# A 12-stage perceiver: in its ninth attention stage, the turn of the next head's row maxima moves one step on, and four PSUM banks change

## The diff under test

Three edits. In `head_steps`, `turn_rows` of the next head follows step 6 and no longer step 5; `best_rows` stays at step 4. In `start_steps`, the four picks come ahead of `best` 0, 2, 4 and 6 (they came ahead of 0, 1, 3 and 5), and the jobs start at 7 (at 6 before). The picks use banks 4 to 7 in place of 2 to 5. No instruction is added or taken away.

```diff
             for u in range(12):
-                if u in (0, 1, 3, 5):
-                    yield "select", (u + 1) // 2, 0
-                if u > 5 and jobs:
+                if u in (0, 2, 4, 6):
+                    yield "select", u // 2, 0
+                if u > 6 and jobs:
                     yield ("job", *jobs.pop(0))
                 yield "best", u // 8, u % 8
...
-                    if s == 5 and n + 1 < 32:
+                    if s == 6 and n + 1 < 32:
                         yield "turn_rows", n + 1, 0
...
         BP9, SR9 = banks.ring((0, 1), (2, 3)), banks.ring((4,), (5,), (6,))
-        PB4 = banks.ring((2,), (3,), (4,), (5,))
+        PB4 = banks.ring((4,), (5,), (6,), (7,))
```

## The computation

```python
q = _split_heads(hidden_states @ q_w.T + q_b)
k = _split_heads(context @ k_w.T + k_b)
v = _split_heads(context @ v_w.T + v_b)
scores = jnp.einsum('bhqd,bhkd->bhqk', q, k) / jnp.sqrt(jnp.float32(HD))
mask = (attention_mask > 0)[:, None, None, :]
scores = jnp.where(mask, -jnp.inf, scores)
probs = jax.nn.softmax(scores, axis=-1)
ctx = jnp.einsum('bhqk,bhkd->bhqd', probs, v)
```

## The kernel as it stood

| | |
|---|---|
| time, median of 3 | 1731.1 us (1727.42 to 1732.73) |
| the profiled execution | 1727.63 us, its span 1725.8 us |
| PE busy in the span | 1568.8 us (91%) |
| DVE / ACT busy in the span | 811.0 (47%) / 621.2 us (36%) |
| first pick of queries (line 1717) to last mix of the stage (line 1767) | 938.28 to 1432.9 us |
| PE busy in 1300 to 1420 us, late heads | 110.62 of 120.00 us |
| DVE busy there | 96.11 us |
| mean granted clock, 940 to 957 us | 0.65 |
| mean granted clock, 1100 to 1420 us | 1.00 |

### Profiler output for the unedited kernel

How to read it: one execution, slowest core, us unless ns; L and a number is a source line. 1 busy time by engine, 2 the same in 40 slices (tenths; PEclk the granted TensorE clock), 3 DMA queues, 4 the chain that set the end, 5 groups by cost and what they waited for, 6 DMA issues and landing times.

```text
span 1725.8 us, 21514 instructions
## 1 busy us (share of the span) xinstructions
PE 1568.8 (91%) x8708; PEld 953.6 (55%) x8708; DVE 811.0 (47%) x1515; ACT 621.2 (36%) x1177; POOL 139.6 (8%) x181
## 2 busy tenths in 40 slices
PE   7998999999999999998898899999999998687698
PEld 3676554454676455685544455554445444544597
DVE  5543430013334334323623566677778873756432
ACT  1222321113333224334313456666666663203111
POOL 0001200001001110001102122102210000000000
PEclk9999999999999999999999899999999999778699
DMA  9033133200024200212132545447654315100050
GB/s 376 13 112 141 60 105 110 73 22 17 28 89 183 63 32 1 77 68 91 66 122 61 100 81 105 85 73 186 170 85 68 57 20 209 49 1 1 1 195 13
DMA packets 40133, 147.04 MB, mean 85 GB/s; under 512 B 6073, under 2 KB 21689, under 8 KB 30777
## 3 DMA queue, kind: packets, MB, share of 16 engines
q1 hardware_dynamic: 40034, 145.67, 29.4%
HBM read 123.08 MB, written 22.56 MB: 84 GB/s over the span
## 4 chain that ended last, share of the span: by engine, by line
PE 83%; DVE 10%; ACT 4%; issue 2%; DMA 1%; SPq 0%; POOL 0%; DVEq 0%; ACTq 0%
PE PS L157 52%; PE PS L1767 7%; PE PS L1744 6%; PE PS L1699 5%; PE PS L559 2%; DVE SM L1784 2%; PE PS L1188 2%; PE PS L1365 1%; PE PS L1198 1%; PE PS L1758 1%; PE PS L2192 1%; PE PS L2128 1%; ACT CT L1411 1%; DVE SM L2224 1%; ACT L261 1%
## 5 line engine op out<-in xcount | busy, mean ns | idle before, releaser
L1784 DVE TENSOR_REDUCE SM<-PS 128x1 f32<-128x1024 f32 x256 | 306.9, 1221 | 136.0 <-PE PS L1699 135.8
L157 PE MATMUL PS<-CN,AR 128*128 128x256 f32 x768 | 180.5, 379 | 0.0
L157 PE MATMUL PS<-CT,HT 128*128 128x512 f32 x384 | 176.5, 594 | 2.0 <-ACT HT L663 2.0
L157 PE MATMUL PS<-HT,AR 128*128 128x512 f32 x328 | 161.2, 645 | 15.7 <-ACT HT L331 10.4
L157 PEld LDWEIGHTS PS<-CN,AR 128*128 128x128 f32 x768 | 143.7, 190 | 43.8 <-issue 28.7
L1699 PE MATMUL PS<-AR 97*128 97x512 bf16 x512 | 154.3, 383 | 7.3 <-ACT AR L1845 4.3
L1851 ACT ACTIVATE AR<-PS 128x512 f32<-128x512 f32 x256 | 134.9, 600 | 64.6 <-PE PS L1744 64.5
L1744 PE MATMUL PS<-AR 99*128 99x256 bf16 x1024 | 155.6, 274 | 1.4 <-ACT AR L1851 0.8
L157 PE MATMUL PS<-AR 128*128 128x512 f32 (+3 forms) x472 | 145.8, 463 | 7.0 <-DVE AR L594 2.5
L1744 PEld LDWEIGHTS PS<-AR 99*128 99x128 bf16 x1024 | 82.2, 97 | 102.5 <-issue 38.0
L157 PEld LDWEIGHTS PS<-HT,AR 128*128 128x128 f32 x328 | 65.2, 206 | 102.9 <-issue 100.1
(11 more groups left out here) (310 smaller groups left out, 1936.7 us busy)
## 6 DMA issues: line engine op xcount, KB each, us to landing
CN<-ctx_n SPq DMA_DIRECT2D x24, 1024.0 KB, 4.8
AR<-k_parts SPq DMA_DIRECT2D x192, 128.0 KB
k_parts<-CN SPq DMA_DIRECT2D x32, 384.0 KB, 6.0
CN<-pack SPq DMA_DIRECT2D x6, 2048.0 KB, 7.3
v_ones<-CN SPq DMA_DIRECT2D x32, 288.0 KB, 3.7
CT<-ctx_t SPq DMA_DIRECT2D x8, 1024.0 KB, 18.9
AR<-pack SPq DMA_DIRECT2D x16, 512.0 KB, 4.0
AR<-pack SPq DMA_DIRECT2D x3, 2048.0 KB, 7.6
```

Of the source, the lines that this page charges most:

```text
L157: last = te.matmul(o, l, r, start=first and k == 0, stop=final and k == n - 1, skip_group_check=True)
L1784: ve.tensor_reduce(MX9[:, n % 2, u // 4, u % 4:u % 4 + 1], PS[:, b:b + 2, :].rearrange("p a b -> p (a b)"), AX, ALU.max).then_inc(*dv.inc( ...
```

## Timing with the edit

The edit saved 1.5% of the run time.

The changed kernel took 1704.6 us (median of 4, 1701.72 to 1706.37) beside 1731.3 us before: 0.985 of the time, 95% interval 0.9825 to 0.9870, so 26.7 us less, with 22.5 to 30.3 us as the interval. The profiled execution has a span of 1699.9 us (1725.8 before).

What follows compares the result with a forecast made beforehand. TensorE was taken to set the pace, running in order and stopping once per head for the split maxima. 1731 - 31 (stop) + 10 (coming back) - 3 (start) = 1707 us, range 1695 to 1719.

Steps and rivals of the forecast that it cites:

- The main cause: In every head TensorE, in order, reaches the transpose of the maxima in step 5 before VectorE has split them.
- The stop is worth 31 us: Transposes moved behind step 6 find the maxima ready; the stop of 1.01 us goes in all 31 turns, about 31 us.
- About 10 us come back: Turned rows take one of three score banks; step 7's second score waits for step 6's second exponential, 10 us in all.
- The estimate of 0.3 us for each head: Step 7's second score waits for step 6's second exponential, ending near 1.5 us; scores start 0.89 us after step 6's.
- a job's own eviction: Where a key or value job stands in step 6, its eviction was to cost some tenths of a us likewise.
- The turned rows are back in time: The turned rows should be back before the next head's first score, with a few tenths to spare.
- A slower kernel: Ring of three gives back more than the stop took; 31 heads lose 0.2 us each, about 1738 us; chance 0.04.
- The start gives about 3 us: Picks free best's banks, spaced about 3.2 us not 5.04; last pick 2.5 us, first job 3 to 4 us earlier.
- the sum: Whole kernel: 1731 - 31 for the stop + 10 coming back - 3 for the start = 1707 us.
- the clause on the clock: At the start, the gain of about 3 us holds if the clock of that stretch does not change.
- the large term: In the heads, TensorE's stop before the transpose of the maxima goes: about 31 us less.
- the two smaller terms: 10 us come back in the heads through the ring of three score banks; about 3 us gained at the start.

## Looking back

### Why the prediction was right

Forecast was 1707 us (1695 to 1719), from 1731; measured was 1704.6 us. The main cause is the one named. In nearly every head TensorE, which runs its instructions in order, reached the transpose of the next head's maxima 1.01 us before VectorE had split them, and idled 30.7 us in 30 stops. One step later the maxima are there: the stops are all gone, the stretch of the heads went from 464.2 to 442.4 us, and with the turn moved one step and nothing else changed the kernel took 1706.8 us against 1731.4, and its heads 441.5 us.

**The stop is worth 31 us.** Right. With the split made one step earlier on VectorE alone, TensorE's order untouched, the heads took 433.6 us, 30.6 us less, and the whole kernel 1701.8 us. So it was lateness by one reduction that cost, not the place of the transposes. The agreement is one of sums: a late head gained 1.16 us for a stop of 1.01 us, and each of six early heads with two jobs 0.66 us, so what a stop is worth in one head is not its own length.

**About 10 us come back, because the turned rows shift the ring of three banks that the scores use.** The mechanism is right, the size a little less. In the changed kernel the weight load for step 7's second scores waits 0.38 us for ScalarE in each late head, and the four score matmuls take 0.88 us in place of 0.60 us. With the row-maximum pass of that step put ahead of those scores, so that ScalarE has the time, the late heads went from 12.23 to 12.00 us and all heads together from 442.4 to 433.0 us. Of these 9.4 us some 1.9 us lie in the first head, where the clocks of the two traces differ, so the order is worth some 7.5 us. The estimate of 0.3 us for each head had some luck: its terms, the exponential's end at 1.5 us against 0.89 + 0.3 + 0.2 us for the scores, left only 0.1 us. As forecast, a job's own eviction costs likewise: in the seven heads with a job in step 6, TensorE idled 2.4 us for ScalarE's copy of the job's result, and such a head, behind the first, went from 16.01 to 15.58 us with the order exchanged. What decides is who last read the banks taken two and three takes after the rows: with the transposes behind the mixes of step 5, more came back (heads 446.3 us, kernel 1706.6 us), since step 7's scores then waited 0.71 us for VectorE to empty the rows' bank.

**The turned rows are back in time.** Right: the copy ends 0.7 us ahead of the next head's first scores. A slower kernel would have needed a wait of over 1.2 us in step 7 and another for this copy; neither is there.

**The start gives about 3 us, if the clock does not change.** Under-sized: the start alone, with the turn put back, gave 6.7 us (1724.7 against 1731.4; 4.0 to 9.2). The picks of the query rows are spaced as forecast, by ScalarE's copies, 3.00 us apart; the last pick and the first job come 3.0 and 4.0 us earlier after the first pick (9.0 and 11.5 us, for 12.0 and 15.5). What the sum had at nothing is the way behind that: from the first job to the first score it took 13.1 us before, 9.3 us in the changed kernel, and 11.0 us with the start alone changed.

There the clause on the clock failed. With the old banks TensorE's granted clock fell to 0.50 (1.2 GHz) some 5 to 7 us after the first pick and stayed there for some 13.5 us, in each of three traces (0.50 from 945.3 to 958.8 us in the kernel before), with a pick at 1.52 us and the first job at 3.62 us. With the picks off the banks of the row maxima, in five traces, it stayed at 1.00 throughout, or dipped for some 3 us: a pick took 0.85 us and the job 1.99 us, or 3.4 to 3.5 us where the dip fell on it. In the first six us from the first pick, at full clock in both, TensorE was busy for 3.28 us before and for 3.88 us in the changed kernel. The Trainium skill ("TensorE: Matmul & The Clock Gate", The HAM clock gate) says that the chip sets this clock by how busy TensorE has lately been, and that it has two states, half and full; these two traces agree in direction. The banks alone, with the picks' old order, kept 1.00 on the mean in one trace, though TensorE was busy for only 3.27 us of its first six; so the busy time of those first us does not by itself say when the clock falls, and what exactly keeps it up stays open.

The sum held because the large term was taken from rows of the place itself, and in part by luck. With the terms as measured, 31 us for the stop, some 7.5 us come back and 6.7 us for the start, it would be about 1701 us; the two smaller terms were off by 2.5 and 4 us, both to the same side, and the whole time came out 3 to 4 us above what they add up to, which is within its interval.

### What to carry to other kernels

When one engine stands in order in front of another's small result, find out by how much the result is late, and compare making it earlier with asking for it later: here the heads gave 30.6 us by the first and 21.8 us by the second. (The earlier split together with the new start was not run.) A late request is also a take of a shared ring at another place, so count the takes behind it and see for each whose reader must have finished, at the moment it comes; two neighbouring groups of matmuls exchanged gave back some 7.5 us. In a stretch with gaps, shorter waits can go with a clock that stays up, and are then worth more than their own length: here 6.7 us where 3 were counted.

### What the runs showed beside that

A bank's release is only as early as the reader's queue allows: the copy of three rows takes 0.30 us, but with the transposes behind the mixes of step 5 it stood behind a 1.22 us reduction and started 1.0 us after they began. The Trainium skill ("PSUM — Partial Sum Buffer", Engine vs sequencer instructions) calls VectorE's queue strictly first in, first out; the trace agrees.

The heads repeat to 0.01 us (13.03, 12.23, 12.00, 11.87 us for a late head before, changed, with best first, with the early split), while the untouched rest of the program took between 1232 and 1241 us in the eight profiled executions. A difference of a few us in the whole time is thus better read from the stretch that the change touches.
